# Softmax transpose in two instructions, one per half of the keys, with the transfers, mask loads and statistics reordered

## The edit

The transpose of a unit's softmax becomes two instructions, one for each half (side) of the keys, and the transfers of a side wait for that side's transpose alone. For layer 0 the mask and context loads follow the transfers instead of standing ahead of them. The mask of a block is loaded once, into a ring of two, and used by both layers; before, it was loaded once for each layer. VectorE's statistics of layer 1, the aggregation and the means and variances of a finished batch now stand between the first and the second sum of a unit, with the aggregation of layer 0 at the unit's start; ScalarE's normalisation of layer 1 is spread over the unit, except in the first block of a batch. At the very end of the program ScalarE issues a part of the last transfers, and the last blocks' instructions are put in another order.

```diff
+        def move_softT(eng, u, l, chunks):
+
+            reached(eng, att_filled, u)
+            for k in range(SIDES):
+                eng.wait_ge(transposed, 2 * u + k + 1)
+                for c in chunks:
+                    for q in range(SIDES):
+                        src, dst = c * CHUNK + q * SQ, c * CHUNK + k * SQ
+                        eng.dma_start(softT[dst:dst + SQ, q], soft[l][src:src + SQ, k]).then_inc(softT_moved[l], 16)
+
         @block.sync
...
 
             def store_out(i, done, count):
                 sp.wait_ge(done, count)
                 sp.dma_start(at(out_blocks, i), res[:, i % RES_RING]).then_inc(out_stored, 16)
 
-
-            def move_softT(u, l):
-                sp.wait_ge(transposed, u + 1)
...
-                            src, dst = c * CHUNK + q * SQ, c * CHUNK + k * SQ
-                            sp.dma_start(softT[dst:dst + SQ, q], soft[l][src:src + SQ, k]).then_inc(softT_moved[l], 16)
-
-            def sp_block(r, norm1=False):
-                move_softT(2 * r, 0)
...
+                move_softT(sp, 2 * r, 0, range(2))
+                if not isinstance(r, int) or r > 0:
+
+                    sp.wait_ge(w_taken, TAKEN + 4 * r - 2)
+                    load_mask(r)
+                if exists(r + 2, BLOCKS):
+
+                    sp.wait_ge(ctx_lo_ready, r + 2)
+                    load_ctx(r + 2)
 
                 reached(sp, x_added, r)
                 sp.dma_start(x_raw[:], at(x_blocks, r)).then_inc(x_loaded, 16)
@@ -260,20 +270,12 @@
 
                     sp.wait_ge(key_neg_ready, SIDES * (r + 2))
                     load_key_mask(r + 2)
-                if not exists(r + 1, BLOCKS):
+                if last:
                     store_out(r - RES_RING, norm1_done, r - RES_RING + 1)
-                move_softT(2 * r + 1, 1)
-                if norm1 and exists(r + 1, BLOCKS):
+
+                move_softT(sp, 2 * r + 1, 1, range(1) if last else range(2))
+                if recycled and not last:
                     store_out(r - RES_RING, norm1_done, r - RES_RING + 1)
-
-                sp.wait_ge(w_taken, TAKEN + 4 * r + 2)
-                load_mask(1, r)
-                if exists(r + 1, BLOCKS):
-                    load_mask(0, r + 1)
-                if exists(r + 3, BLOCKS):
-
-                    sp.wait_ge(ctx_lo_ready, r + 3)
-                    load_ctx(r + 3)
 
             def load_first_ctx(k):
                 sp.dma_start(ctx_raw[:, k], at(ctx_blocks, 0)[:, k]).then_inc(first_ctx_loaded[k], 16)
...
 
-            def act_unit(i, l, n=None, norm0=False, norm1=False):
+
+            def act_unit(i, l, n=None, norm0=False, norm1=False, first=False):
                 def normalise_meanwhile(m):
+                    if l == 0 and norm1 and not first:
+                        normalise(1, i - 1 - RES_RING, n - 1, m, norm1_done)
                     if l == 1 and norm0:
                         normalise(0, i - 1 - LAG, n - 1, m, norm0_done)
 
@@ -582,13 +586,13 @@
                 exponentials(u, l, 1)
                 if l == 0 and exists(i + 1, BLOCKS):
                     split_ctx_hi(i + 1)
-                if l == 0 and norm1:
+                if l == 0 and norm1 and first:
                     for m in range(KT):
                         normalise(1, i - 1 - RES_RING, n - 1, m, norm1_done)
 
-            def act_block(i, n=None, norm0=False, norm1=False):
+            def act_block(i, n=None, norm0=False, norm1=False, first=False):
                 for l in range(LAYERS):
-                    act_unit(i, l, n, norm0, norm1)
...
                 dve.wait_ge(divided, 2 * u + 2)
-                flat = soft[l][:, :, :, :, :, :, :].rearrange("p s f r c g k -> p (s f r c g k)")
-                nc.vector.transpose(flat, flat).then_inc(transposed, 1)
+                for k in range(SIDES):
+                    flat = soft[l][:, k].rearrange("p f r c g k -> p (f r c g k)")
+                    nc.vector.transpose(flat, flat).then_inc(transposed, 1)
 
...
             def take_out(l, r):
-                dve.wait_ge(mask_loaded[l], 16 * (r + 1))
+                dve.wait_ge(mask_loaded, 16 * (r + 1))
                 for m in range(KT):
                     dve.wait_ge(w_filled, 4 * r + 2 * l + m + 1)
                     dst = masked_out[:, m, :] if l == 0 else att1[:, r % ATT_RING, m, :]
                     nc.vector.scalar_tensor_tensor(out=dst, in0=out_bank(2 * r + l, m), scalar=bias_out[:, l, m:m + 1],
-                                                   in1=mask_bc[l][:], op0=ALU.add, op1=ALU.mult)\
+                                                   in1=mask_bc[:, r % MASK_RING, :], op0=ALU.add,
...
+
+
+            def aggregate(l, n):
+                dve.wait_ge(stats_done[l], KT * BLOCKS_PER_BATCH * (n + 1))
                 dve.sem_inc(dve_waited)
-                for l in layers:
-                    for m in range(KT):
-                        a = nc.vector.bn_aggr(mean_var[l][:, m, :], stats[l][:, m, :, :].rearrange("p b s -> p (b s)"))
-                a.then_inc(aggregated, 1)
-
-                dve.wait_ge(aggregated, n + 1)
+                for m in range(KT):
+                    a = nc.vector.bn_aggr(mean_var[:, l, m, :], stats[l][:, m, :, :].rearrange("p b s -> p (b s)"))
+                a.then_inc(aggregated[l], 1)
+
+
+            def means_and_variances(n, lo, hi, batch):
+                if lo == 0:
+                    dve.wait_ge(aggregated[0], batch + 1)
+                if hi == LAYERS:
+                    dve.wait_ge(aggregated[1], batch if lo == 0 else batch + 1)
 
                 reached(dve, norm_ready, n)
-                for l in layers:
-                    nc.vector.tensor_scalar(neg_mean[:, l, :], mean_var[l][:, :, 0], -1.0, None, ALU.mult)
-                    v = nc.vector.tensor_scalar(var_eps[:, l, :], mean_var[l][:, :, 1], EPS, None, ALU.add)
-                v.then_inc(var_ready, 1)
-
-
-
-
-            def dve_block(i, b=None, added=None, recycled=False, after=None, layers=range(LAYERS)):
...
+            def dve_block(i, b=None, added=None, recycled=False, done=None, layers=range(LAYERS)):
                 r = i - 1
                 before = b is not None
+
+                def layer1_statistics():
+                    dve.wait_ge(res1_added, r - LAG)
+                    statistics(1, r - LAG - 1, added)
+
                 for l in layers:
                     u = 2 * i + l
+                    if l == 0 and done is not None:
+                        aggregate(0, done)
                     if exists(u - 1, UNITS):
                         transpose_soft(u - 1, 1 - l)
                     for hf in range(HALVES):
@@ -743,16 +764,18 @@
                             store_o_lo(u - 2, l, g)
                     sums(u, l, 0)
                     invert(u, l, 0)
+                    if l == 0 and done is not None:
+                        if added is not None:
+                            layer1_statistics()
+                            aggregate(1, done - 1)
+                        means_and_variances(done, 0, 1 if added is None else LAYERS, done)
                     sums(u, l, 1)
                     invert(u, l, 1)
                     if l == 1 and before:
                         dve.wait_ge(x_added, r + 1)
                         statistics(0, r, b)
-                    if l == 0 and added is not None:
-                        dve.wait_ge(res1_added, r - LAG)
-                        statistics(1, r - LAG - 1, added)
-                    if l == 0 and after is not None:
-                        after()
+                    if l == 0 and added is not None and done is None:
+                        layer1_statistics()
                     if before:
                         if l == 1 and recycled:
...
```

More of the change, by code:

```diff
@@ L50 @@
 ATT_RING = 8
+MASK_RING = 2
 LAG = 4
@@ L103, in build_attention @@
         o_lo = sb("o_lo", [P, KT, BLK], f32r)
-        mask0 = sb("mask0", [P, BLK])
-        mask1 = sb("mask1", [P, BLK])
-        mask_bc = [mask0, mask1]
+        mask_bc = sb("mask_bc", [P, MASK_RING, BLK])
         key_mask = sb("key_mask", [P, PAIRS, CHUNK])
@@ L112, in build_attention @@
         stats = [sb(f"stats{l}", [P, KT, BLOCKS_PER_BATCH, 6]) for l in range(LAYERS)]
-        mean_var = [sb(f"mean_var{l}", [P, KT, 2]) for l in range(LAYERS)]
+        mean_var = sb("mean_var", [P, LAYERS, KT, 2])
         var_eps = sb("var_eps", [P, LAYERS, KT])
@@ L166, in build_attention @@
         key_neg_ready = sem("key_neg_ready")
-        stats_done, aggregated, var_ready = sem("stats_done"), sem("aggregated"), sem("var_ready")
+        stats_done, aggregated = [[sem(f"{what}{l}") for l in range(LAYERS)] for what in ("stats_done", "aggregated")]
+        var_ready = sem("var_ready")
         last_x_added, last_norm0_done = sem("last_x_added"), sem("last_norm0_done")
@@ L234, in load_key_mask, with load_mask @@
                       .then_inc(keymask_loaded, 16)
-            def load_mask(l, i):
```

(106 more changed lines are left out.)

5 lines of the change are left out of this document (3 added, 2 removed).

## The program it belongs to

```python
def layer(x, ctx, masks, W_in, b_in, W_out, b_out):   # x, ctx: (16, 256, 2048), masks: (16, 1, 2048)
    q, k, v = split(ctx.transpose(0, 2, 1) @ W_in.T + b_in)        # 8 heads of 32, chunks of 64
    scores = einsum("bnqhd,bnkhd->bnhqk", q, k) / sqrt(32)
    scores = scores + where(key_mask > 0, 0, -1e9)
    out = einsum("bnhqk,bnkhd->bnqhd", softmax(scores), v)
    out = (out.reshape(N, T, C) @ W_out.T + b_out).transpose(0, 2, 1) * masks + x
    mu = mean(out, axis=2); var = mean((out - mu) ** 2, axis=2)
    return (out - mu) * rsqrt(var + 1e-5)
x = layer(x, ctx, masks, *weights0)
x = layer(x, ctx, masks, *weights1)
```

## The kernel as it stood

| | before |
|---|---|
| time, median of 3 (lowest to highest) | 2033.47 us (2028.66 to 2039.02) |
| the profiled execution's own time, and its span | 2034.08 us, 2032.3 us |
| granted TensorE clock, mean | 0.981 |
| TensorE matmuls busy | 1884.7 us, 93% |
| VectorE busy | 1794.9 us, 88% |
| GpSimd busy | 1576.3 us, 78% |
| ScalarE busy | 1127.8 us, 55% |
| DMA engines busy, bytes moved | 55.6%, 279.02 MB |
| TensorE idle before attention, of this until `softT` landed | 59.1 us, 48.3 us |
| softT transfers | 1024, 4.9 us from issue to landing (median) |
| chain that ended last, shares | PE 40%, VectorE 13%, DMA 13%, issue 12%, GpSimd 11%, SyncE's issues 9% |

### Its profile

How to read it: one execution, slowest core, us unless ns; L and a number is a source line. 1 busy time by engine, 2 the same in 40 slices (tenths; PEclk the granted TensorE clock), 3 DMA queues, 4 the chain that set the end, 5 groups by cost and what they waited for, 6 DMA issues and landing times.

```text
span 2032.3 us, 95195 instructions
## 1 busy us (share of the span) xinstructions
PE 1884.7 (93%) x40460; PEld 1601.3 (79%) x40460; DVE 1794.9 (88%) x2070; ACT 1127.8 (55%) x1596; POOL 1576.3 (78%) x872
## 2 busy tenths in 40 slices
PE   8999998989999999999999999899998999999983
PEld 6888877878778787887778878787787888878772
DVE  6899988989889898998889989898998999989886
ACT  3455545645556555555555555565565555555554
POOL 5777878778778787887787887787887878878864
PEclk9999999999999999999999999999999999999996
DMA  4555546556466465565565655554664655655553
GB/s 120 118 126 135 140 99 151 147 128 150 116 149 154 112 159 136 130 161 135 129 149 131 146 149 132 140 148 112 164 154 108 158 135 133 162 136 133 145 135 131
DMA packets 156875, 279.37 MB, mean 137 GB/s; under 512 B 57008, under 2 KB 58288, under 8 KB 156848
## 3 DMA queue, kind: packets, MB, share of 16 engines
q1 hardware_dynamic: 156848, 279.02, 55.6%
HBM read 111.16 MB, written 33.55 MB: 71 GB/s over the span
## 4 chain that ended last, share of the span: by engine, by line
PE 40%; DVE 13%; DMA 13%; issue 12%; POOL 11%; SPq 9%; ACT 2%; DVEq 0%; POOLq 0%; ACTq 0%
PE proj L328 18%; DMA softT<-soft 12%; SPq L252 7%; PE scores L435 7%; PE scores L328 7%; PE att L453 6%; DVE soft L666 5%; POOL ctx_lo L877 4%; POOL soft L887 3%; DVE total L684 2%; POOL soft L882 2%; DVE o_lo L655 2%; PE proj L338 1%; DVE top L674 1%; SPq L229 1%
## 5 line engine op out<-in xcount | busy, mean ns | idle before, releaser
L882 POOL TENSOR_TENSOR soft<-soft,top 128x1024 f32<-128x1024 f32 x256 | 490.2, 1919 | 267.3 <-DVE top L674 267.1
L887 POOL TENSOR_TENSOR soft<-soft,inv_total 128x1024 f32<-128x1024 f32 x256 | 487.2, 1917 | 54.6 <-DVE inv_total L688 54.6
L535 ACT ACTIVATE v<-proj 128x512 f32<-128x512 f32 x256 | 138.7, 593 | 433.9 <-PE att L453 432.4
L684 DVE TENSOR_REDUCE total<-soft 128x16 f32<-128x1024 f32 x256 | 311.2, 1216 | 76.8 <-ACT soft L541 76.8
L666 DVE TENSOR_TENSOR soft<-scores,key_neg 128x1024 f32<-128x1024 f32 x256 | 309.0, 1207 | 43.9 <-PE scores L435 43.4
L680 DVE STREAM_TRANSPOSE soft<-soft 128x2048 f32<-128x2048 f32 x128 | 295.3, 2307 | 58.6 <-POOL soft L887 58.6
L674 DVE TENSOR_REDUCE top<-soft 128x16 f32<-128x1024 f32 x256 | 312.3, 1220 | 8.8
L541 ACT ACTIVATE soft<-soft 128x1024 f32<-128x1024 f32 x256 | 270.3, 1056 | 60.1 <-POOL soft L882 59.2
L328 PE MATMUL proj<-ctx_hi,w_in_lo 128*128 128x512 f32 x898 | 291.2, 405 | 4.4 <-POOL ctx_lo L877 3.7
L521 ACT ACTIVATE k<-proj,bias_in 128x512 f32<-128x512 f32 x256 | 176.5, 690 | 198.1 <-PE proj L328 131.0
L328 PE MATMUL proj<-ctx_hi,w_in_hi 128*128 128x512 f32 x898 | 283.3, 397 | 0.0
(11 more groups left out here) (81 smaller groups left out, 3284.7 us busy)
## 6 DMA issues: line engine op xcount, KB each, us to landing
softT<-soft SPq DMA_DIRECT2D x1024, 128.0 KB, 4.9
mask<-mask_dram SPq DMA_DIRECT2D x128, 256.0 KB, 3.9
x_raw<-x_dram SPq DMA_DIRECT2D x64, 512.0 KB, 6.5
out_dram<-res SPq DMA_DIRECT2D x64, 512.0 KB
ctx_raw<-ctx_dram SPq DMA_DIRECT2D x63, 512.0 KB, 6.8
key_mask<-mask_dram SPq DMA_DIRECT2D x128, 64.0 KB, 3.0
res<-w_in_t_dram SPq DMA_DIRECT2D x3, 256.0 KB, 5.2
res<-w_in_t_dram SPq DMA_DIRECT2D x1, 768.0 KB, 6.6
```

The source lines that it names most:

```text
L684: nc.vector.reduce_sum(total[:, l, hf, :], per_softmax(soft[l], hf), AX.XY).then_inc(totalled, 1)
L882: nc.gpsimd.tensor_tensor(by_side(soft[l], hf), by_side(soft[l], hf), per_key(top[:, l, hf, :]), ALU.subtract).then_inc(shifted, 1)
L887: nc.gpsimd.tensor_tensor(by_side(soft[l], hf), by_side(soft[l], hf), per_key(inv_total[:, l, hf, :]), ALU.mult).then_inc(divided, 1)
```

## A guess before measuring

The prediction took a ring through all engines to bound the kernel. From 2033 us it took 37 for waits before attention and 20 for batch boundaries, and added 4 for VectorE instructions: about 1980 us, range 1942 to 2018.

## On the chip

Run time went down by 2.9%.

The changed kernel takes 1971.75 us (median of 4, 1970.55 to 1973.57) against 2031.07 us before on the same chip. The ratio is 0.9713 (95% interval 0.9664 to 0.9762), so the change makes the kernel about 59 us faster. The prediction was 1980 us, range 1942 to 2018.

A forecast was written before the change was run, and what follows sets the result against it.

The forecast's parts named there:

- a ring through all engines: Attention, scores, softmax, division, transpose, transfers, then the same layer's attention one block later; said to set the time, 31.35 us per block.
- 145 us of room: TensorE's own work, 29.0 us per block, would allow 2.3 us less per block, about 145 us over 62 blocks.
- the first half is ready early: Layer-0 transpose in two instructions: first half ready at about 1020.0 us, so transfer issue starts about 1.4 us earlier.
- 1 us less from landing: Layer-0 transfers: with mask and context traffic behind them, landing was estimated to take 1 us less.
- frees some transfer time: Masks loaded once per block instead of twice; claimed to free some transfer time, with no size given.
- 37 us for the waits before attention: TensorE's waits before attention: of 2.4 us gained per block about 0.6 us counted, 37 us in all.
- 20 us for the boundaries: Batch boundaries: statistics ahead of the second sum start GpSimd's second division about 2 us sooner; 20 us over 15 boundaries.
- 8 us for 128 more VectorE instructions: Cost on VectorE of 128 added instructions, some 0.06 us each, about 8 us, half of it hidden.
- transfers limited by the engines that move them: Slower case: first four transfers land no earlier and VectorE, 88% busy, pays; about 2045 us, chance of slower 0.06.

## Review

### Why the time was right, and which of its reasons held

The main cause: before the change, the eight transfers that carry a layer-0 softmax to its transposed place (`softT`) landed, by the median, 14.6 us after the start of an attention, just when the next attention was due, and TensorE waited for them in 37 units, 48.3 us in all. Two small parts of the change act on that. Loading the mask once per block instead of twice, by itself, took the kernel from 2039.85 to 1997.92 us (ratio 0.978): the slowest of the eight transfers landed 4.5 us after its issue instead of 6.4, and the wait for them fell to 7.2 us. Issuing the eight transfers with the side of the keys as the outermost loop, by itself, gave a ratio of 0.982, a slowest landing of 5.9 us and a wait of 21.4 us. The second cause is the batch boundary: with the statistics put back behind the second sum, the changed kernel lost 17 to 20 us, and each boundary unit went from 16.25 to 18.15 us. Together with the statistics (and a new order at the end of the program) those two parts give a ratio of 0.973, against 0.971 for the whole change, whose interval reaches from 0.966 to 0.976.

A third part, the mask and context loads put behind the transfers, brings the slowest landing down to 2.4 us in the changed kernel, yet nothing measurable is lost without it. It was not run by itself on the kernel before. There it might have taken away the same waits, so what is shown is that it was not needed, not that it could do nothing.

Point by point:

- The prediction said that the kernel is held by a ring through all engines, and that TensorE's own work would allow 29.0 us per block. This held: a block in the middle of a batch now takes 2 x 14.66 = 29.3 us, and TensorE was busy 978 of the 1000 us from 500 to 1500 us, before 943. Of the 145 us of room about 60 were forecast as what could be had, and 59 were measured.
  The windows view of after, from 500 to 1500 us (window, length, busy us of PE, PEld, DVE, ACT, POOL, granted clock, DMA share, GB/s):

```profile
500.00:1500.00 1000.00, 978.29 (x21195) 832.06 (x21195) 934.94 (x1132) 597.08 (x840) 832.03 (x457) 1.00 0.52 137
```

- It said that the first half is ready early, so that issue starts 1.4 us earlier. This happened, 1.1 us (2.8 instead of 3.9 us after attention), but it is worth nothing: with one transpose instruction instead of two the kernel had a ratio of 0.971, as with two. This is the step that failed. The prediction credited a start that was no longer needed once landing was short. Before, with the loads ahead, the two transposes with the new order of transfers did not start the issue earlier at all (4.2 us after attention, against 3.9), because SyncE held the context load, and all behind it, until GpSimd had made `ctx_lo`. The trace of before shows it: GpSimd is done at 1020.56 us, the context load goes out at 1020.91 and the first transfer at 1021.74, whatever half of the transpose is ready at 1020.0.

```profile
1018.18 2.38 POOL L877 TENSOR_TENSOR ctx_lo<-ctx_raw,ctx_hi 128x1024 fp32r<-128x1024 f32 x1
```

- It put the mask and context traffic behind the transfers and estimated 1 us less from landing. The mechanism came, the size was off: the slowest landing fell from 6.4 to 2.4 us, 4 us. And the place was not needed: with the loads ahead again the ratio was 0.971, with the split undone as well 0.973.
- It said that loading the masks once frees some transfer time. This stood there without a number, and of the parts run by themselves it was the largest, 42 us. The order of the eight transfers was not seen at all; it stood in the diff as an exchange of loops.
- It counted 37 us for the waits before attention. It had cut its gains per block down to what TensorE idled there (59 us in all), which was a sound limit. But it booked the 37 us on the split and the moved loads, and a kernel without both lost nothing that can be told from noise. That the sum came out close is luck in so far as the parts that it had left at nothing drew on the same waits.
- It counted 20 us for the boundaries, by a second division that starts 2 us sooner. The size was right, 17 to 20 us, and the transpose behind that division does start 1.8 us sooner (2.65 instead of 4.48 us after attention). The path was another: the transfers behind it had time to spare either way. TensorE stood still 3.2 us in the boundary unit with the statistics late and 1.3 us in the changed kernel, and the longest of these waits was for `masked_out`, which VectorE makes after the statistics (1.21 and 0.65 us).
- It counted 8 us for 128 more VectorE instructions, half hidden, by an estimate of 0.06 us each that no row of before shows. Busy time of the transposes rose from 295.3 to 303.1 us, which is 7.8 us or 0.06 us each; no cost shows in the time.
- As the way to a slower kernel it named transfers limited by the engines that move them. Half of it was true, and it was the reason for the gain: landing hung on what else was in the queues, and the change took 17 MB of 279 MB out.

The parts are not additive. Alone, the mask gives 42 us, the order 37 us and the statistics with the end of the program 16 us, 95 in all; together they give 56. Once the transfers land before they are needed, more slack is worth nothing.

What is left in a middle unit is TensorE's own work. In eleven middle units of the changed kernel, from 742 to 936 us, TensorE was busy 14.41 to 14.58 us of 14.55 to 14.73. In the boundary unit from 771.41 to 787.66 us it was busy 14.96 of 16.25 us. The new end of the program was not run by itself; the last seven distances between attention starts add up to 107.1 us before and 110.2 after, and from the last attention start to the end it is 31.6 and 32.7 us, so nothing speaks for a gain there.

### What to carry to other kernels

When a transfer's landing sits on the ring, list everything that is issued within some microseconds ahead of it on the same queue and ask of each piece whether it has to move at all; here a redundant load of 256 KB cost 42 us, while the earlier start that a second transpose instruction gave was worth nothing. Where the next user of the transfers is only just kept waiting, a part of a microsecond in landing decides many waits. Loops over several small transfers are worth a look for their order. And before a part of a change is credited with the gain, undo it alone on the new kernel, and do it alone on the old one: here the part that the change is named for was worth nothing, and two parts that gave 42 and 37 us alone shared one pool of waiting. An engine's wait that gets shorter is not yet the path of the gain; list the idle times of the engine that sets the pace, here TensorE, in the same unit of both traces.

### What the hardware showed that was not expected

- The order of the eight transfers of 128 KB that bring a softmax to its transposed place, with the same bytes, the same issue time (0.59 us each) and one transpose, changed the time by 1.8% (0.9817). With the side (the half of the keys) as the innermost loop, the first four move data within partitions 0 to 63 and the last four within 64 to 127; with the side outermost, two of each alternate. The Trainium skill, "SBUF — State Buffer", section "Door 1: The DMA port swizzle (why [64,N] ≈ [32,N])", says that partitions 0 to 63 reach only 8 of the 16 ports of SBUF and 64 to 127 the other 8, so that four transfers in a row on one half would share 8 ports. The trace agrees in direction for layer 0, with the loads ahead: the slowest landing was 5.9 us against 6.4. For layer 1, with no load right ahead, it does not: there the slowest landing had a median of 2.4 us in either order (side innermost in the kernel with only the mask changed, outermost in the one with only the order changed). So the order matters only beside other traffic. The old order also reads the same 32 partitions twice in a row, and the reason is not shown.
- A transfer of 128 KB from one part of SBUF to another landed 2.2 to 2.4 us after its issue in the changed kernel, where nothing large is right ahead of it, and 4 to 8 us, for layer 0 in the middle of a batch, with the store, the masks and the context of before ahead. The Trainium skill, "DMA: Bandwidth & Descriptors", section "Queues, rings and completion order", says that each DMA engine consumes the descriptors of one issuer's queue in ring order; the trace agrees, since the slowest of the same eight transfers landed in 2.4 us with the loads behind them and in 4.5 us with them ahead. The output store counted for little: with it right ahead of the loads as well, the slowest landing was 4.2 us.
- One mask load of 256 KB less ahead of them shortened the slowest landing by 1.9 us (6.4 to 4.5), though the mean share of the DMA engines was only 55.6% before. A mean share does not tell how long a transfer waits: before, they were busy 89% in the unit of a layer-0 move from 769.88 to 785.58 us, and 33% in the unit after it.
